# Causal mask by a select of GpSimd, keys in order of tokens, and expert weights fetched by SyncE

**Profile.** One profiled execution on the slowest core, in us unless ns is written; L12 is line 12 of the kernel. 1 busy time (PEld: TensorE's weight loads), 2 busy tenths in 40 slices (PEclk: granted clock), 3 DMA queues, 4 the chain that ended last, 5 costly groups with the idle time before them and its releaser, 6 DMA issues. The chain is left out here.

```text
span 2082.2 us, 52113 instructions
## 1 busy us (share of the span) xinstructions
PE 1710.5 (82%) x20249; PEld 1223.2 (59%) x20249; DVE 1522.9 (73%) x3483; ACT 1204.8 (58%) x2290; POOL 1198.1 (58%) x802
## 2 busy tenths in 40 slices
PE   3899999999999999998986999864575656668383
PEld 2688888888888888887973444321222222226383
DVE  5788888888888888886264666667999999984021
ACT  5677777777777777775542333464555454543152
POOL 4366666666667666664010000007999999973674
PEclk9999999999999999998997999977999999996597
DMA  2122222222222222223623322004444444420486
GB/s 91 45 59 61 59 61 54 60 60 61 59 61 60 53 61 59 61 61 103 227 92 102 97 86 91 3 8 151 142 161 161 143 161 142 162 71 13 157 262 185
DMA packets 218853, 198.13 MB, mean 95 GB/s; under 512 B 159928, under 2 KB 178176, under 8 KB 218560
## 3 DMA queue, kind: packets, MB, share of 16 engines
q1 hardware_dynamic: 206496, 167.49, 26.9%
q0 software_dynamic: 7888, 25.20, 3.6%
q10 hardware_dynamic: 4224, 2.10, 0.3%
HBM read 153.06 MB, written 44.21 MB: 95 GB/s over the span
## 5 line engine op out<-in xcount | busy, mean ns | idle before, releaser
L691 POOL TENSOR_TENSOR at_prob_l<-at_prob 128x1152 bf16<-128x1152 f32 x257 | 541.6, 2107 | 143.0 <-ACT at_prob L486 138.0
L486 ACT ACTIVATE at_prob<-at_psS 128x384 f32<-128x384 f32 x774 | 378.6, 489 | 200.8 <-PE at_psS L342 125.2
L1445 PE MATMUL ms_psY<-ms_part_y,ident 128*128 128x512 f32 x512 | 258.7, 631 | 165.3 <-DVE ms_part_y L1530 123.7
L342 PE MATMUL at_psS<-at_q,at_k 80*128 80x128 bf16 x2322 | 362.7, 220 | 0.0
L341 PE MATMUL at_psS<-at_q,at_k 128*128 128x128 bf16 x2322 | 360.6, 219 | 0.6 <-ACT at_prob L486 0.6
L564 DVE CUSTOM_DVE_ANT_0 at_seen<-at_psM,w_causal 128x384 bf16<-128x384 f32 (+3 forms) x530 | 275.8, 521 | 72.4 <-PE at_psM L353 65.4
L1490 POOL TENSOR_TENSOR ms_inject<-ms_du,ms_b_all 128x1024 f32<-128x1024 f32 x128 | 301.0, 2352 | 20.2 <-DVE xT L1523 12.8
L1461 ACT ACTIVATE ms_decay<-delta,mb_aneg 128x512 f32<-128x512 f32 x256 | 177.0, 692 | 203.3 <-DVE xT L1523 200.3
L371 PE MATMUL at_psO<-at_vp,at_prob 128*128 128x65 bf16 x2304 | 288.4, 193 | 0.0
L373 PE MATMUL at_psO<-at_vp,at_prob_l 128*128 128x65 bf16 x2304 | 288.3, 194 | 0.0
L372 PE MATMUL at_psO<-at_vp,at_prob 128*128 128x64 bf16 x2304 | 286.1, 192 | 0.0
(11 more groups left out here) (251 smaller groups left out, 3782.1 us busy)
## 6 DMA issues: line engine op xcount, KB each, us to landing
ms_b_all<-bc_rows SPq DMA_DIRECT2D x64, 512.0 KB, 4.8
ms_c_all<-bc_rows SPq DMA_DIRECT2D x64, 512.0 KB, 3.9
v_by_token<-at_vs SPq DMA_DIRECT2D x33, 512.0 KB, 2.8
at_vp<-v_by_token SPq DMA_DIRECT2D x528, 32.0 KB, 2.2
heads_out<-at_outs SPq DMA_DIRECT2D x512, 32.0 KB, 1.9
m_share<-share_rows SPq DMA_DIRECT2D x128, 128.0 KB, 2.9
pr_o<-heads_out SPq DMA_DIRECT2D x28, 512.0 KB, 3.4
sorted_in<-in_blank_rows SPq DMA_DIRECT2D x1, 2515.5 KB, 10.4
```

Of the source, the lines that this page charges most:

```text
L342: ins = pe.matmul(out, k2[0:KAUG, slot, key, :], q2[0:KAUG, slot, t, :], start=False, stop=key < t, skip_group_check=True)
L486: act.activation(prob[:, ph % PBUFS, j * 384:(j + 1) * 384], psS[:, (3 * ph + j) % 2, 0:384], ACT.Exp, scale=HD ** -0.5).then_inc(probs, 1)
L691: pool.tensor_tensor(prob_l[:, ph % PBUFS, :], prob[:, ph % PBUFS, :], prob_h[:, ph % PBUFS, :], ALU.subtract).then_inc(low_probs, 1)
L1445: ins = pe.matmul(psY[:, c, half], ident[:], part_y[:, v % 3, half], start=False, stop=n == NS - 1)
```

**Timings so far.**

| | before |
|---|---|
| time, median of 3 runs | 2083.01 us (2081.06 to 2085.82) |
| profiled execution, time | 2084.02 us |
| profiled execution, span | 2082.2 us |
| 62 to 990 us (attention), TensorE busy | 915.10 of 928.00 us, granted clock 0.99 |
| 400 to 500 us, busy: TensorE, VectorE, ScalarE, GpSimd | 100.00, 83.82, 77.37, 68.48 us |
| 400 to 500 us, matmuls of the mask (L345) | 57 |
| score blocks in all (L341) | 2322 |
| GpSimd's low halves (L691), count and mean | 257, 2107 ns |
| 1970 to 2000 us, TensorE busy; DMA share; rate | 29.59 us; 0.89; 289 GB/s |
| 2000 to 2030 us, the same | 24.28 us; 0.82; 259 GB/s |
| first expert input transposed; last store issued | 1960.28 us; 2057.19 us |
| first up-projection (L1843), start and idle before | 1963.37 us, 2.40 us for its weights |

**Task.**

```python
wei = jnp.einsum('hbqd,hbkd->hbqk', q, k) * hs ** (-0.5)
wei = jnp.where(causal, wei, -jnp.inf)
wei = jax.nn.softmax(wei, axis=-1)
out = jnp.einsum('hbqk,hbkd->hbqd', wei, v)
...
expert_id = jnp.argmax(scores, axis=-1)
h = jnp.einsum('bsh,ehf->ebsf', x, w1) + b1[:, None, None, :]
h = jax.nn.gelu(h, approximate=False)
y = jnp.einsum('ebsf,efh->ebsh', h, w2) + b2[:, None, None, :]
out = jnp.einsum('ebsh,bse->bsh', y, one_hot)
```

**Patch.** The mask matmul is gone. Keys of a block are laid out in order of position, and after the exponential GpSimd sets the probabilities of future keys on the two diagonal blocks to zero by one `affine_select` over 128x256 elements, ahead of the subtraction, with a semaphore of its own between the two. The mask of the row maxima is laid out to match. In the last layer SyncE reads the expert's row number into a register and fetches its weights by a plain DMA; the first eight fetches are issued during the scatter, the others each after the inputs of their four tiles.

```diff
@@ attention, TensorE
-                    ins = pe.matmul(out, k2[0:KAUG, slot, key, :], q2[0:KAUG, slot, t, :], start=False, stop=key < t,
+                    ins = pe.matmul(out, k2[0:KAUG, slot, key, :], q2[0:KAUG, slot, t, :], start=False, stop=True,
                                     skip_group_check=True)
-                    if key == t:
-                        ins = pe.matmul(out, identb, mask_kq, start=False, stop=True, skip_group_check=True)
@@ attention, ScalarE and VectorE (k only; q as before)
+            def by_step(ap):
+                return ap.rearrange("p (h t x) -> p t x h", h=8, x=TT)
+
+            def pack_k(dst, slot, lo, half):
+                return dst[lo:lo + HD, slot].rearrange("p t (x i) -> p t x i", x=TT)[:, :, :, half * 8:half * 8 + 8]
@@ attention, GpSimd
             def low_part(p, ph):
                 pool.wait_ge(probs, 3 * p + 5)
+                big = PHASES[ph][0]
+                ends = prob[:, ph % PBUFS, :].rearrange("p (n i x) -> p n i x", i=HEADS, x=TT)[:, big:PT + 1:PT - big]
+                pool.affine_select(ends, ends, [[0, 2], [1, HEADS], [HEADS, TT]], ALU.is_ge, 0.0, 0, -1).then_inc(masked, 1)
+                pool.wait_ge(masked, p + 1)
                 pool.tensor_tensor(prob_l[:, ph % PBUFS, :], prob[:, ph % PBUFS, :], prob_h[:, ph % PBUFS, :],
                                    ALU.subtract).then_inc(low_probs, 1)
@@ last layer, SyncE
+        def fetch(sp, j):
+            first = sp.value_load(w_row[0:1, j:j + 1], min_val=0, max_val=(NE - 1) * P)
+            sp.dma_start(w[:, j % TR, :], w_rows[bass.ds(first, P), :]).then_inc(w_loaded[j % TR], 16)
...
+            @block.sync
+            def _(sp):
+                sp.wait_ge(hot_ready, 4)
+                for j in range(TR):
+                    fetch(sp, j)
...
                 sp.dma_start(xin[:, h, 0:n], xs_d[f * P:(f + n) * P, :].rearrange("(t p) e -> p t e", p=P)).then_inc(x_loaded[h], 16)
+                for j in range(f, f + n):
+                    if j >= TR:
+                        sp.wait_ge(y_ps, j - TR + 1)
+                        fetch(sp, j)
@@ last layer, GpSimd
-            def fetch(j):
-                if j >= TR:
-                    pool.wait_ge(y_ps, j - TR + 1)
-                pool.indirect_dma_start(w[:, j % TR, :], None, w_rows[:], bass.IndirectOffsetOnAxis(ap=w_row[:, j:j + 1], axis=0)
-                                        ).then_inc(w_loaded[j % TR], 16)
...
-            for j in range(TR):
-                fetch(j)
             for j in range(SORTED):
-                if j + TR < SORTED:
-                    fetch(j + TR)
                 send(j)
```

More of the change, by code:

```diff
@@ L241, in _, with attention_block @@
             evict(NG - 1)
-def attention_block(nc, xh, xl, wq, wk, wv, identb, causal, mask_kq, row_mask, vd, od, aug, x, bias, o, o_loaded):
+def attention_block(nc, xh, xl, wq, wk, wv, identb, causal, row_mask, vd, od, aug, x, bias, o, o_loaded):
     with ExitStack() as ctx:
@@ L271, in attention_block @@
         split_high, split_low = sem("split_high"), sem("split_low")
+        masked = sem("masked")
         score_ps, probs, low_probs, pv_done = sem("score_ps"), sem("probs"), sem("low_probs"), sem("pv_done")
@@ L464, in pack @@
                 return dst[lo:lo + HD, slot, :, half * 64:half * 64 + 64].rearrange("p t (h x) -> p t h x", x=TT)
+            def by_step(ap):
+                return ap.rearrange("p (h t x) -> p t x h", h=8, x=TT)
+            def pack_k(dst, slot, lo, half):
+                return dst[lo:lo + HD, slot].rearrange("p t (x i) -> p t x i", x=TT)[:, :, :, half * 8:half * 8 + 8]
             def take(i, slot, kind, step):
                 half = step % 2
-                first, again, at = (q1, q2, 0) if kind == "q" else (k1, k1, HD)
+                first, again, at, put, read = (q1, q2, 0, pack, by_tile) if kind == "q" else (k1, k1, HD, pack_k, by_step)
                 if step < 2:
                     act.wait_ge(proj_ps, i + 1)
-                    act.activation(pack(first, slot, 0, half), by_tile(psP[half * HD:half * HD + HD, i % 2, :]), ACT.Copy).then_inc(high_out, 1)
+                    act.activation(put(first, slot, 0, half), read(psP[half * HD:half * HD + HD, i % 2, :]), ACT.Copy).then_inc(high_out, 1)
                 else:
                     act.wait_ge(high_out, copied(i) - 3 + half)
-                    act.activation(pack(again, slot, at, half), pack(first, slot, 0, half), ACT.Copy).then_inc(high_out, 1)
+                    act.activation(put(again, slot, at, half), put(first, slot, 0, half), ACT.Copy).then_inc(high_out, 1)
             def take_v(i, half, stored):
@@ L542, in low_k @@
                 dve.wait_ge(high_out, copied(i) - 3 + half)
-                dve.tensor_tensor(pack(k2, slot, 0, half), by_tile(psP[at:at + HD, i % 2, :]), pack(k1, slot, 0, half),
+                dve.tensor_tensor(pack_k(k2, slot, 0, half), by_step(psP[at:at + HD, i % 2, :]), pack_k(k1, slot, 0, half),
                                   ALU.subtract).then_inc(low_out, 1)
@@ L657, in turn_v @@
                     for t in range(PT):
-                        src = vd[tile * P + h * GROUP_TOK + t * TT:tile * P + h * GROUP_TOK + (t + 1) * TT, :].rearrange("x (i d) -> i x d", i=HEADS)
+                        src = vd[tile * P + h * GROUP_TOK + t * TT:tile * P + h * GROUP_TOK + (t + 1) * TT, :].rearrange("x (i d) -> x i d", i=HEADS)
                         sp.dma_start(vp[:, slot + h, t, 0:2 * HD], src).then_inc(v_loaded[slot // 2], 16)
@@ L1208, with mamba_block @@
 MAMBA = ["skip_w", "in_w", "conv_w", "conv_b", "wdbc", "wd2", "wd2_b", "a_log", "w_d", "out_w", "ident"]
-def mamba_block(nc, x, xT, skip_w, in_w, conv_w, conv_b, wdbc, wd2, wd2_b, a_log, w_d, out_w, ident, bc_d, passed, half, norm_sems, delta, rows, v, token_no, wr, br):
+def mamba_block(nc, x, xT, skip_w, in_w, conv_w, conv_b, wdbc, wd2, wd2_b, a_log, w_d, out_w, ident, bc_d, half, norm_sems, delta, rows, v, token_no, wr, br):
     CH, NS, KW, RANK = 2, 16, 4, 64
@@ L1683, in moe1_block @@
         w_row = sb("w_row", [P, SORTED + LOOKAHEAD], I32)
+        TR = 8
+        w = sb("w", [P, TR, ROW1])
+        w_loaded = [sem(f"w_loaded{k}") for k in range(TR)]
+        def fetch(sp, j):
+            first = sp.value_load(w_row[0:1, j:j + 1], min_val=0, max_val=(NE - 1) * P)
+            sp.dma_start(w[:, j % TR, :], w_rows[bass.ds(first, P), :]).then_inc(w_loaded[j % TR], 16)
         with ExitStack() as rc:
@@ L1743, in _ @@
                 dve.wait_ge(counted, 1)
-                restart, limits, tile_no, part_no = (numbers[:, a:b] for a, b in NUMBERS)
+                restart, limits, tile_no, _ = (numbers[:, a:b] for a, b in NUMBERS)
                 step(dve.tensor_copy(total[:], psR[:, 1].rearrange("p t e -> p e t")))
@@ L1765, in _ @@
                 step(dve.tensor_reduce(expert[:], passed_ends[:], AX.X, ALU.add))
-                step(dve.tensor_scalar(expert[:], expert[:], NE - 1.0, float(P), ALU.min, ALU.mult))
-                step(dve.tensor_scalar(w_row[:], expert[:], part_no, None, ALU.add))
+                step(dve.tensor_scalar(w_row[:], expert[:], NE - 1.0, float(P), ALU.min, ALU.mult))
+                dve.sem_inc(hot_ready, 1)
                 for q in range(TILES // 4):
@@ L1779, in _ @@
                 pool.wait_ge(sorted_, 16 * TILES)
-        TR = 8
-        w = sb("w", [P, TR, ROW1])
         xin = sb("xin", [P, 2, 4, E + 1])
@@ L1789, in moe1_block @@
         x_loaded, y_stored = ([sem(f"{n}{h}") for h in range(2)] for n in ("x_loaded", "y_stored"))
-        w_loaded = [sem(f"w_loaded{k}") for k in range(TR)]
         xsT_ready, h_ps, hid_ready, y_out, y_ps, x_ps, ids_ready = (sem(n) for n in (
@@ L1947, in four_layers @@
         const_loaded = ctx.enter_context(nc.semaphore("const_loaded"))
-        passed = ctx.enter_context(nc.semaphore("passed"))
         norm_sems = [ctx.enter_context(nc.semaphore(f"ln_{n}")) for n in (
@@ L1975, in four_layers @@
         with ExitStack() as c:
-            w, loads = weights(c, ["wq", "wk", "wv", "causal", "mask_kq", "row_mask", "bp"])
+            w, loads = weights(c, ["wq", "wk", "wv", "causal", "row_mask", "bp"])
             p, splits = cut(c, w, ["wq", "wk", "wv"])
@@ L1987, in four_layers @@
             o = xT[:].rearrange("p (s k c) -> p s k c", s=4, k=KC)
-            attention_block(nc, xh, xl, p["wq"], p["wk"], p["wv"], identb[:], w["causal"], w["mask_kq"], w["row_mask"], vd, od, aug,
+            attention_block(nc, xh, xl, p["wq"], p["wk"], p["wv"], identb[:], w["causal"], w["row_mask"], vd, od, aug,
                             x, w["bp"], o, o_loaded)
@@ L2005, in four_layers @@
             back = xT[:].rearrange("p (t e) -> p t e", e=E)
-            mamba_block(nc, x, xT, *[w[n] for n in late], ident, bc_d, passed, half, norm_sems, delta, rows, v, w["token_no"], w["wr"], w["br"])
```

(4 more changed lines are left out.)

**Outcome.** The edit saved 2.4% of the run time.

The changed kernel takes 2033.36 us (median of 4 runs, 2032.09 to 2034.32) against 2084.41 us for the kernel before on the same chips: a ratio of 0.9756, 95% interval 0.9739 to 0.9773, or 51 us less. The profiled execution has a span of 2029.2 us against 2082.2 us.

A forecast was written before the change was run, and what follows sets the result against it. The prediction took TensorE to bound attention and GpSimd's 2.56 us of issues to exceed TensorE's 1.89 us per last-layer tile. From 2083 us it took 28 for attention and 14 for the last layer: 2041 us, range 2024 to 2064.

The forecast's parts named there:

- The last layer's term: Last layer's tiles: GpSimd left one issue of 1.27 us, so TensorE or the DMA engines set the pace; 14 us off.
- the 28 us for attention's groups: Attention: about 30 us from removing the mask matmuls, less 2 us for the select, giving 28 us off.
- the price of the matmul: Attention on TensorE: each mask matmul takes 0.06 us, 516 in all, so removing them gives about 30 us.
- a deduction for the select: Start of a group in attention: the select on GpSimd nearly uses up the slack before TensorE's need; 2 us taken off.
- the new order of keys: Attention: it changes only strides of copies that have slack; no time was given for it.
- The pace: Last layer: 39 tiles at about 1.95 us with 3 us of slow clock end near 2041 us.
- The deduction for the DMA engines: Last layer: last store at 2041 against 2057 us, yet 14 us taken, since DMA, at share 0.89, may hold it back.
- The early fetch of the first eight weights: Start of the last layer's tiles: the first tile starts 2 us earlier.
- SyncE's register load: Last layer, on SyncE: the load should hide behind eight tiles.
- The other side: Attention: select takes over 2 us, GpSimd over 18 us a group, TensorE waits; 2325 us. Chance of slower 0.06.

**Why the prediction was right, and where its steps missed.**

The prediction gave 2041 us, from 28 us off in attention and 14 us off in the last layer. Measured were 2033.4 us beside 2084.4 us, 51 us less, of which the half in attention alone gave 31.3 us and the half in the last layer alone 22.1 us. The direction, both causes and the range held. The last layer's term was sized a third too low, and three small ones in attention erred against each other: that the 28 us for attention's groups were met to a few tenths (28.2 measured between the first and the last maxima) is luck, as the price of the matmul was taken too high and a deduction for the select was wrong.

**The main cause, attention: TensorE no longer does the mask matmul.** The prediction priced 516 of them at 0.06 us, 30 us. With the mask matmul alone put back into the changed kernel, a group of attention took 13.97 us again instead of 13.53, exactly the time of before, and the kernel took 2059.8 us, 26.4 us more (a stretch of untouched code was 2.0 us shorter there). That is 0.055 us for each of eight matmuls in a group and 28.1 us from the first maxima to the last; the predicted price was read from two starts with two decimals and so came out nearly a tenth too high. The Trainium skill ("TensorE: Matmul & The Clock Gate", section "Wait — 56ns, not 53.3ns?") has 55.6 ns between the starts of matmuls of 128 columns at the full clock of 2.4 GHz. This case agrees: 55 ns at a granted clock of 1.00, with a weight load of its own for every matmul.

**The select on GpSimd was to cost 2 us; it costs none.** The prediction held that at the start of a group TensorE wants the low half so soon that the select nearly uses up the slack, and took 2 us off. The size of the select was nearly right (0.72 us with its semaphore, 0.6 forecast), and so was the place where it is tight. The reading of TensorE's need was wrong. The prediction had it want, half a microsecond after the last exponential of a phase, the low half that GpSimd only begins then (at 459.34 us). The values that TensorE starts at 459.81 us use the one of the subtraction before, ready at 458.61, and the other is used at 463.37. So the least margin was 1.20 us, and with the select 0.39 us of it are left. With the select left out 35 groups took 473.65 us, with it 473.64.

**The prediction missed the end of attention, 2.2 us.** It took the new order of keys to change only strides of copies that have slack. The values of attention are loaded in the new order too, and 16 loads then take SyncE 8.6 us to issue instead of 11.9. Within the groups this is idle time, but at the end the last stores queue behind the loads and the projection waits for those. With the old order of the values put back in attention, the step from GpSimd's last maxima to the projection went from 20.4 to 22.7 us, and a group stayed as it was. Why a load read head by head takes longer to issue was not tried; in the new order the values of eight tokens are one stretch in memory.

**The last layer was to give 14 us and gave 22: the term that was mis-sized.** The mechanism was right: GpSimd issued a fetch and a store for each tile, 2.56 us together, where TensorE needs 1.89 us. In the kernel before, TensorE waited 12.6 us for weights and VectorE 30.4 us for stores that had not landed; both waits are gone. With each store issued twice in the changed kernel, so that GpSimd again has two issues a tile while the weights stay on SyncE, the kernel took 2059.0 us, 25.6 us more. GpSimd's issues came every 1.26 us to the end, also when the last weights had been fetched and the DMA engines were at a share of 0.16. The prediction had the last store issued at 2041 us instead of 2057, 16 us, and took 14. In the changed kernel's trace it was issued at 2007.51 us; as this trace is 30.46 us ahead at the last layer's first transpose, that is 2038.0 us on the scale of the trace before. The 8 us between 14 and 22 have three parts:
- The pace, 3 us. The prediction held 1.95 us a tile plus 3 us of slow clock. TensorE ran at 1.895 us a tile and waited for no weight: from the first transpose to the last down-projection it took 75.9 us against 93.1, and the last store was issued 1.8 us after that down-projection instead of 3.8.
- The deduction for the DMA engines, 2 us. They had shown a share of 0.89 at 289 GB/s, and this was taken for a limit. Over 30 us of the changed kernel they moved 344 GB/s at 0.98, and TensorE was busy throughout. Whether they could have fed a faster TensorE was not tried.
- The drain, 3.1 us, which the prediction left out. From the last store's issue to the first read back of the results it took 9.1 us before and 6.0 us now. It is 9.1 us in each of the three kernels where GpSimd issues to the end without rest (the kernel before, the one with attention alone changed, the one with its stores issued twice) and 5.9 to 6.0 us in the five others, so it goes with the backlog. It isn't the transfer: the last store landed 2.2 us after its issue in the kernel before as in the changed one, and the DMA engines then stood still until the read. What fills the rest the traces don't show.

The early fetch of the first eight weights was to let the first tile start 2 us earlier. With these fetches put behind the scatter again, the tiles took 2.7 us more, of which 1.45 us is TensorE's first wait. SyncE's register load hides, as forecast: SyncE has 7.58 us for the transfers of four tiles and waits for TensorE in them. The Trainium skill ("DMA: Bandwidth & Descriptors", section "SWDGE vs HWDGE vs iDMA") says that a GpSimd core computes the descriptors of its DMAs in software, and that SyncE's are made by hardware. No run here shows how either makes them. What the traces show is the time: an issue occupied GpSimd for 0.96 us and came every 1.26 us, and fetches in a row took SyncE 0.92 to 1.02 us each, register loads included (four in 3.69 us in the kernel that fetches the first weights late, eight in 8.19 us in the changed one). So an issue was not much cheaper on SyncE; the gain is that fetch and store are issued side by side. By an estimate from these rows the two in turn, 1.26 + 0.92 us, would still have been over the 1.89 us of a tile.

The other side, a select as slow as the subtraction with 2325 us, did not come about: the select of 256 columns took 0.64 us where the subtraction's rate gave an estimate of 0.47, and a group became shorter, not longer.

**What to carry to other kernels.**

Where one engine is busy to the last and another has idle time in the same loop, work moved across is worth its full spacing on the first, and costs nothing on the second as long as its result is still ready when the first one reaches it. Read that margin at its tightest place, and from the rows of both engines; here it went from 1.20 to 0.39 us. Count issues per tile on the engine that issues indirect DMAs before blaming the bandwidth; a share of 0.9 on the DMA engines alone did not show that they set the pace. At the end of a stage look at the queue that carries the last stores: what stands ahead of them in it is on the path there, though it is free in the loop.

**What the runs showed of the hardware.**

- A plain load of 32 KB took SyncE 0.54 us to issue where the source was read as one stretch, and 0.75 us where it was read head by head (16 issues in 8.57 and 11.92 us); the median time to landing was 1.9 and 2.2 us.
- GpSimd's issue of an indirect DMA took 0.93 to 1.00 us, and the next one came 1.23 to 1.31 us after it, for 526 KB of weights as for a 66 KB store (128x128 f32).
- In the last layer 344 GB/s were moved at a share of 0.98 of the DMA engines, and TensorE did not wait.
- A select over 128x256 f32 took GpSimd 0.64 us, 2.5 ns a column, beside 1.83 ns a column in the subtraction of 1152 columns.
- The 930 us of untouched code between projection and last layer varied by 3 us between the eight programs (927.6 to 930.7 us). What makes it was not looked for.
